# Causal attention stage: four heads per score group, one PSUM bank for turned probabilities

**Trace summary.** One profiled execution on the slowest core, in us unless ns is written; L12 is line 12 of the kernel. 1 busy time (PEld: TensorE's weight loads), 2 busy tenths in 40 slices (PEclk: granted clock), 3 DMA queues, 4 the chain that ended last, 5 costly groups with the idle time before them and its releaser, 6 DMA issues.

```text
span 659.3 us, 13678 instructions
## 1 busy us (share of the span) xinstructions
PE 612.7 (93%) x4556; PEld 488.1 (74%) x4556; DVE 469.4 (71%) x1476; ACT 386.7 (59%) x1160; POOL 284.2 (43%) x484
## 2 busy tenths in 40 slices
PE   9988879999979999989997889999999999999994
PEld 5676557878757667666676778887877888888883
DVE  2688998777967856868784687788686765555556
ACT  2487688979943548776875545655555654333221
POOL 2536676757722005544944744343463224222002
PEclk9999789999999999999999999999999999999997
DMA  8700004511040040000000000000001111000001
GB/s 246 255 1 2 1 1 94 166 32 66 1 161 1 0 177 16 2 2 2 1 2 1 1 2 2 1 1 1 2 1 50 48 49 49 2 0 1 1 1 64
DMA packets 7690, 24.84 MB, mean 38 GB/s; under 512 B 2141, under 2 KB 3101, under 8 KB 7005
## 3 DMA queue, kind: packets, MB, share of 16 engines
q1 hardware_dynamic: 7621, 23.97, 11.2%
HBM read 22.92 MB, written 1.05 MB: 36 GB/s over the span
## 4 chain that ended last, share of the span: by engine, by line
PE 69%; DVE 16%; ACT 7%; issue 6%; POOL 1%; DVEq 0%; POOLq 0%; ACTq 0%
PE bank L921 13%; PE bank L365 11%; PE bank L934 6%; PE bank L846 4%; PE bank L806 4%; PE bank L713 3%; PE bank L822 3%; PE bank L862 3%; DVE A L1454 3%; PE bank L362 2%; PE bank L406 2%; ACT A L1068 2%; ACT A L1206 2%; DVE A L1463 2%; PE bank L590 2%
## 5 line engine op out<-in xcount | busy, mean ns | idle before, releaser
L365 PE MATMUL bank<-ident,A 128*128 128x128 f32 x800 | 117.2, 280 | 14.4 <-POOL A L1906 8.3
L365 PEld LDWEIGHTS bank<-ident,A 128*128 128x128 f32 x800 | 91.5, 144 | 32.2 <-POOL A L1906 15.6
L1906 POOL TENSOR_SCALAR A<-A 128x256 f32<-128x256 f32 x128 | 83.2, 661 | 46.4 <-DVE A L1445 45.3
L1929 POOL TENSOR_SCALAR A<-A 128x256 f32<-128x256 f32 x128 | 59.3, 483 | 76.0 <-DVE A L1676 76.0
L1206 ACT ACTIVATE A<-bank,A 128x256 f32<-128x256 f32 x128 | 59.0, 473 | 56.1 <-DVE A L1682 56.1
L1929 POOL TENSOR_SCALAR A<-A,sum_d 128x128 f32<-128x128 f32 (+1 forms) x128 | 52.8, 434 | 54.4 <-DVE sum_d L1644 54.1
L921 PE MATMUL bank<-RF 128*128 128x512 f32 x288 | 67.7, 390 | 0.0
L1068 ACT ACTIVATE A<-A 128x256 f32<-128x256 f32 x128 | 63.5, 501 | 0.0
L921 PEld LDWEIGHTS bank<-RF 128*128 128x128 f32 x288 | 53.3, 188 | 10.6
L1258 ACT ACTIVATE A<-bank 128x512 f32<-128x512 f32 x32 | 19.0, 598 | 69.8 <-PE bank L921 69.8
L1187 ACT ACTIVATE A<-A,nmin_d 128x128 f32<-128x128 f32 (+1 forms) x128 | 56.4, 446 | 5.6 <-DVE nmin_d L1630 5.6
(11 more groups left out here) (185 smaller groups left out, 1511.4 us busy)
## 6 DMA issues: line engine op xcount, KB each, us to landing
MW<-moe_dram SPq DMA_DIRECT2D x8, 768.0 KB, 4.3
MW<-ffn_dram SPq DMA_DIRECT2D x3, 768.0 KB, 16.4
MW<-m_q_dram SPq DMA_DIRECT2D x2, 1024.0 KB, 7.1
MW<-m_o_dram SPq DMA_DIRECT2D x1, 2048.0 KB, 9.7
MW<-m_kcq_dram SPq DMA_DIRECT2D x2, 768.0 KB, 6.6
XT<-x_t_dram SPq DMA_DIRECT2D x2, 512.0 KB, 5.3
X<-x_dram SPq DMA_DIRECT2D x1, 1024.0 KB, 13.6
WEa<-c_sel_dram SPq DMA_DIRECT2D x1, 832.0 KB
```

Source lines behind the costliest of these rows:

```text
L365: return pe.transpose(dst, src, ident[:])
L1906: last = pool.tensor_scalar(w, w, sum_b[:, n % 4, s:s + 1], 1.0, ALU.mult, ALU.mult)
L1929: last = pool.tensor_scalar(w, w, sums[:, n % ring, s:s + 1], 1.0, ALU.mult, ALU.mult)
```

**Old kernel.**

| what | value |
|---|---|
| time, median of 3 runs (lowest to highest) | 662.65 us (658.74 to 663.8) |
| the profiled execution's own time / its span | 661.11 / 659.3 us |
| busy over the span: PE, DVE, ACT, POOL | 93%, 71%, 59%, 43% |
| score products (L713), first and last start | 244.0 and 347.3 us |
| PE busy from 250 to 350 us, four stretches of 25 us | 24.76, 22.58, 24.56, 22.35 us |
| ACT busy in the same stretches | 20.98, 18.34, 19.56, 18.29 us |
| DVE busy in the same stretches | 18.30, 17.94, 18.05, 20.47 us |
| granted TensorE clock in them | 1.00 each; 0.91 from 350 to 370 us |
| mask and row minimum (L1630), two of them per head | 353 ns mean |
| output projection, then the next queries and keys, in the chain from 293.69 us | 1.92 and 1.72 us |
| ACT copies of 128x512 from PSUM in 250 to 350 us | 12, 584 ns mean |

**Computes.**

```python
B, S, _ = hidden_states.shape          # 4, 256, 256
q, k, v = (proj(Wq), proj(Wk), proj(Wv))          # 16 heads of 16
q = q * cos + rotate_half(q) * sin
k = k * cos + rotate_half(k) * sin
scores = jnp.einsum('bhqd,bhkd->bhqk', q, k) / math.sqrt(HD)
scores = jnp.where(causal, -jnp.inf, scores)
attn = jax.nn.softmax(scores, axis=-1)
out = jnp.einsum('bhqk,bhkd->bhqd', attn, v)
out = out.transpose(0, 2, 1, 3).reshape(B, S, H)
return jnp.einsum('bsh,oh->bso', out, Wo)
```

**Patch.** Scores are made four heads at a time, one on each group of 32 rows, into banks 0 to 3; the group is issued at the end of every odd step, for the two steps behind it. Turned probabilities go to bank 4 alone, the even head at the start of a step, the odd head late in it, and DVE's copy of the even head is made in the same step, where it was one later. The products that nothing reads are gone. The rotation of the context is cut in four, one piece a step; half of the layer's statistics is taken earlier; ACT's part of the next stage comes behind its copy.

```diff
-                def scores(m):
-                    b, h = m // DP, 2 * (m % DP)
+                def scores(j):
+                    b, h = j // 4, 4 * (j % 4)
...
-                    ps = [claim((2 * m + u) % 3, (d_max, 2 * m + u + 1)) for u in range(2)]
+                    ps = [claim(u, (d_max, 4 * j + u + 1)) for u in range(4)]
                     c = 16 * (b % 2) + 4 * (h // 8) + h // 4 % 2
                     for s in range(2):
-                        for u in range(2):
-                            r = 32 * ((h + u) % 4)
+                        for u in range(4):
+                            r = 32 * u
                             last = pe.matmul(ps[u][:, s * S:s * S + (s + 1) * P], qkt[r:r + AD, c, s * P:(s + 1) * P],
                                              qkt[r:r + AD, c + 2, 0:(s + 1) * P], start=True, stop=True)
                             if s:
                                 last.then_inc(d_s, 1)
 
-                def turn(m):
-                    keep_busy(1, 3)
-                    for n in (2 * m, 2 * m + 1):
-                        ps = claim(3 + n % 2, moved(d_evd, d_eva, n))
-                        pe.wait_ge(d_norm, n + 1)
-                        for at in (0, P, 2 * P):
-                            last = transpose(ps[:, at:at + P], pd[:, n % 6, at:at + P])
-                        last.then_inc(d_pt, 1)
+                def turn(n):
+                    pe.wait_ge(d_norm, n + 1)
+                    ps = claim(4, moved(d_evd, d_eva, n))
+                    for at in (0, P, 2 * P):
+                        last = transpose(ps[:, at:at + P], pd[:, n % 6, at:at + P])
+                    last.then_inc(d_pt, 1)
...
                 for k in range(DP * B + 5):
                     b, i = k // DP, k % DP
                     T = 2 * b + 2
-                    if k < 2:
-                        keep_busy(3 + 7 * k, 5)
-                    if k + 1 < DP * B:
-                        scores(k + 1)
+                    if 2 <= k < DP * B + 2:
+                        turn(2 * (k - 2))
...
                     if 2 <= k < DP * B + 2:
-                        turn(k - 2)
+                        turn(2 * (k - 2) + 1)
                     if k >= 5 and k % 2:
                         mix((k - 5) // 2)
+                    if k % 2 and k + 1 < DP * B:
+                        scores((k + 1) // 2)
                     if k >= DP * B:
                         latent_step(k - DP * B)
...
@@ ScalarE, stage_d
                 for k in range(DP * B + 3):
-                    if k >= DP * B:
-                        latent_step(k - DP * B - 1)
...
-                        copy(ptd[:, n % 8, :], bank[3 + n % 2][:, 0:384]).then_inc(d_eva, 1)
+                        copy(ptd[:, n % 8, :], bank[4][:, 0:384]).then_inc(d_eva, 1)
+                    if k >= DP * B:
+                        latent_step(k - DP * B - 1)
                     if k < DP * B:
                         for n in (2 * k, 2 * k + 1):
                             act.wait_ge(d_max, n + 1)
...
@@ VectorE, stage_d
-                                last = dve.tensor_tensor_reduce(ns_d[:, n % 3, o:o + w], bank[n % 3][:, s * S:s * S + w],
+                                last = dve.tensor_tensor_reduce(ns_d[:, n % 3, o:o + w], bank[n % 4][:, s * S:s * S + w],
...
-                    n = 2 * (k - 3)
+                    n = 2 * (k - 2)
                     if 0 <= n < AH * B:
                         dve.wait_ge(d_pt, n + 1)
                         if n >= 8:
                             dve.wait_ge(d_av, (n - 8) // 4 + 1)
-                        dve.tensor_copy(ptd[:, n % 8, :], bank[3 + n % 2][:, 0:384]).then_inc(d_evd, 1)
+                        dve.tensor_copy(ptd[:, n % 8, :], bank[4][:, 0:384]).then_inc(d_evd, 1)
...
-                    if k == DP + 4:
-                        context_rope()
-                    if k == 3 * DP:
-                        statistics(3, 0)
+                    if DP + 4 <= k < DP + 8:
+                        context_rope(k - DP - 4)
+                    if k in (2 * DP + 4, 3 * DP):
+                        row_statistics(3, 0, k // (3 * DP))
```

More of the change, by code:

```diff
@@ L1516, in ternary_weights, with context_rope @@
                     last.then_inc(quant, 1)
-            def context_rope():
-                dve.wait_ge(ld["ctxr"], 16)
-                dve.wait_ge(ld["mrope"], 16)
+            def context_rope(piece):
                 kv, hf = KVR[:, :, 0, :], CTX // 2
-                dve.wait_ge(y_ready, 3 * TILES)
-                for s in range(2):
+                if piece == 0:
+                    dve.wait_ge(ld["ctxr"], 16)
+                    dve.wait_ge(ld["mrope"], 16)
+                    dve.wait_ge(y_ready, 3 * TILES)
+                if piece < 2:
+                    s = piece
                     dve.tensor_tensor(kv_cos[:, s::2, :], kv[:, s::2, :],
@@ L1526, in context_rope @@
                     for a in range(2):
-                        last = dve.tensor_tensor(kv_sin[:, s::2, a * hf:(a + 1) * hf], kv[:, s::2, (1 - a) * hf:(2 - a) * hf],
+                        last = dve.tensor_tensor(kv_sin[:, s::2, a * hf:(a + 1) * hf],
+                                                 kv[:, s::2, (1 - a) * hf:(2 - a) * hf],
                                                  mrope[:, 1, s, a * hf:(a + 1) * hf].unsqueeze(1).broadcast_to([P, B, hf]),
                                                  ALU.mult)
[L1530 to L1533, removed]
+                    if piece == 1:
+                        link(last)
+                    return
+                last = dve.tensor_tensor(KVR[:, :, piece - 2, :], kv_cos[:, :, :], kv_sin[:, :, :], ALU.add)
+                if piece == 3:
+                    last.then_inc(kvr_done, 1)
             def x_rest(p, banks=(6, 7)):
```

**Estimate beforehand.** The prediction took a loop through all engines, 6.6 us per two steps against 6.5, as the bound. With projections and ACT's moves it added 13 to 17 us, less 3 at the start: likeliest 675 us, range 650 to 692.

**Outcome.** The kernel now needs 3.9% more time.

The changed kernel takes 687.4 us (median of 4 runs, 685.31 to 692.15) against 663.22 us before (4 runs, 658.74 to 664.32): a ratio of 1.0388, 95% interval 1.0326 to 1.0449. It is slower by 24 us. The profiled execution took 692.15 us, with a span of 690.4 us; that was the slowest of the four, and the spans of the other three lie between 683.5 and 686.2 us. Its mean granted clock over the span, 0.938, is the lowest of the four too (the others 0.945 to 0.950), so its trace shows somewhat more of the loss than a median execution: 31 us over the profiled one before, not 24.

What follows compares the result with a forecast made beforehand.

Steps and rivals of the forecast that it cites:

- PE loses work but the time does not follow: Attention stage: PE would lose 23 us of work (13 scores, 7 unread products, 3 start), but time was expected not to follow.
- A loop through all engines, closed once in two steps: New step order: scores, minima, exponentials, copies, turns and values form a loop of 5.9 us, 6.6 with hand-overs.
- ACT's move of heads: ACT's moves of heads and values ahead of its copy: about 2 us more in each of three batches.
- eight hand-overs at an estimated 0.1 us: Passing work between engines around the loop: raises its 5.9 us to 6.6 per two steps.
- The 13 to 17 us for this loop: Attention stage: time added by the loop, the projections of each batch's last step and ACT's moves together.
- the four pairs of steps with a projection at their end: Projections of a batch's last step (1.92 and 1.72 us, 0.5 hidden) join the loop: some 7 us over four batches.
- 6.5 us for two steps now: Time of two attention steps in the kernel before, set against the new loop's 6.6 us.
- The single bank only as a link in the scores' loop: ACT's copy frees the only bank for the next even head, with which PE's next odd step begins; copy 0.49 us.
- Less the 3 us of the start: Start of the stage: dropping the unread products there saves about 3 us, subtracted from the 13 to 17 us.
- More idle PE may also cost clock: PE's clock: more idle time may lower it; no size was given.
- The other side, 641 us if PE's work set the step: Rival: copies come early enough, PE's work still sets the step, 23 us come off; faster by over 1%: chance 0.25.

**Why the prediction had the direction and missed the size.**

**What the measured outcome comes from.** The change made the kernel slower by 24 us, 663.2 to 687.4 us (3.9%), because each engine now waits for the next in a ring, with a fallen clock on top. "Turn" is the transpose of a head's divided probabilities on PE. First, the place of the scores: the groups of four heads stand last in PE's odd step. With the group moved to behind the even head's turn and nothing else touched, the kernel took 669.65 us, 1.4% over the one before instead of 3.9%; a part of that gain is the clock, which rose with it. Second, both heads' turned probabilities go through one PSUM bank. That was shown in the old kernel and not in the changed one, whose other banks are taken: with its early score pairs, turned through one bank in the new order, it took 677.8 us, 2.75% over before; with two banks and the same order 665.58 us, 0.7% over (this one also without one unread product a step, and all of those taken out alone cost 0.4%, so that does not explain its gain). Third, the clock: with unread products in PE's gaps, which held it at 1.00 from 250 to 350 us, the changed kernel took 678.97 us, 2.8% over. With one bank, score groups of four heads behind the even turn (1.4% over before) took less time than pairs there (2.75%), so four heads on four row groups seem no loss; but that comparison also has the unread products and the small moves of the change in it (the rotation of the context, the statistics, ACT's next stage), and none of these moves was run alone. The parts don't add up simply, since the waits overlap.

**PE loses work but the time does not follow: held.** The prediction took 23 us of work off PE and expected no gain. It put four heads' scores at 0.9 us against 1.7 for two pairs; the trace has 0.90. The Trainium skill, "TensorEngine Tiling (Array Packing)", Restrictions and Gotchas, has different row tiles write to different PSUM banks. So does this kernel, which takes four banks and leaves one for turning; heads that share a bank were not run. The work taken off was worth nothing: the old kernel without its unread products, some 10 us of PE work, took 662.0 against 659.9 us.

**A loop through all engines, closed once in two steps: held, and so did its links.** The prediction named scores, minima, exponentials, ACT's copy, the single bank, the even turn, and round to the next scores. In the trace after the change DVE waits 26.7 of 100 us for scores and ACT 25.4 for minima, where the first was 9.1 and the second 3.0. The even head's turn in the odd step started 0.14 us after ACT's copy had ended in all eleven odd steps from 250 to 350 us. The profile puts some of these waits down to POOL's division, but that had ended at least 0.86 us before; there it is no link of the ring. One round without a projection, at a granted clock of 1.00, took 6.98 us from even turn to even turn (327.22 to 334.20), of which 0.48 is ACT's move of heads, which the prediction counted apart: 6.5 against its 6.6. Its eight hand-overs at an estimated 0.1 us had no row; from a copy to PE they were 0.14.

**The 13 to 17 us for this loop: nearly right.** The changed kernel at a clock of 1.00 lost 2.8%, about 18 us, its added products included. The parts come out too, from the starts of the exponentials: the four pairs of steps with a projection at their end (predicted 7 us more) took 8.4 us more than before, the other eleven (predicted some 8, the moves of heads in it) 10.0. The comparison with "6.5 us for two steps now" was loose: the 104 us from the first to the last score start span 30 steps and not 32, so two steps took 6.9 us, and 6.4 in the eleven pairs without such a projection. The loop's 6.6 is without them as well, so the term stays near nothing, 0.2 us a round.

**The single bank only as a link in the scores' loop: too narrow.** With scores out of its way the bank still cost: the old kernel's score pairs with one bank were 18 us slower, and DVE waited 27.8 us for the even head's turn, against 14.1 with two banks. Even turn, DVE's copy, odd turn and ACT's copy can't overlap there, because both heads are written to the same 384 columns of that bank, and each copy must be done before the next turn. The Trainium skill, "PSUM — Partial Sum Buffer", Terms, has TensorE's write and another engine's read in the same bank and quadrant at once as an error. No run here let them overlap.

**"Less the 3 us of the start": failed.** The unread products of the first two steps were to give 3 us back. Taking all unread products out of the old kernel gave nothing (662.0 against 659.9 us), and its clock fell to 0.74 from 240 to 260 us; from start to start of the exponentials the first four steps took 16.3 us there instead of 12.3.

**"More idle PE may also cost clock", with no size in the sum: this is the step that failed most.** The granted clock fell from 1.00 to 0.81 and 0.72, and with PE's gaps filled the kernel took 678.97 us instead of 687.4, 2.8% instead of 3.9%: about 8 us (3 to 12 by the intervals). The output projection, which in these kernels stands inside the loop, took 3.41 us at low clock and 1.73 at high. Between 249 and 349 us the clock fell to its lower level six times and came back; in the trace before it did not fall there at all. The Trainium skill tells of such a case in "TensorE: Matmul & The Clock Gate", A second HAM failure mode (HAM is its name for what gates the clock): a bf16 kernel in which PE idled briefly between groups of matmuls while it cycled through PSUM banks, and the clock swung between its two levels. The trace agrees, in float32: the clock fell where new waits of 0.3 to 2.1 us stood ahead of the turns, and moving the scores alone brought it back to 0.93 and 0.83. The forecast of 675 us is near what the order and the bank alone cost (679); the 12 us that are missing are mostly the clock (8) and the start that wasn't won (3).

**The other side, 641 us if PE's work set the step: did not come.** In no run did the lighter PE bring the time down; PE was busy 81 of 100 us in the best placing of the score groups, and that still lost 1.4%.

**What to carry to other kernels.**

When work is batched (four heads for two) at the cost of a PSUM bank, write down for both orders the ring of waits that closes through that bank, with each engine's place in its own order; work taken off an engine pays nothing while such a ring sets the step. The producer that starts the next round belongs where its inputs are just free: here some 9 us (1.3 points) were lost one place too early and 16 us (2.5 points) at the step's end. And check what the profile names as the end of a wait against the times of the others that it also waited for: here POOL, which it named, had been done for 0.86 us or more. Last, a new wait on PE is priced twice, once as the wait and once as the lower clock of the work around it, so the sum needs a term for both.

**What the runs showed of the hardware.**

- TensorE's granted clock changed with the order of the waits, with the same instructions or fewer. The old kernel's stage without unread products kept 1.00 in three stretches of 20 us and 0.91 in a fourth with the old order, where PE was busy 17.8 to 19.1 us of each 20; after the change, busy 77% and 83% of two stretches of 50 us, it had 0.81 and 0.72. Since slow products count as busy for longer, the busy share hides that loss: PE's busy time over the whole span even rose, from 612.7 to 616.5 us, with less work to do.
- A transpose that waited for a copy of ACT or DVE to free its bank started 0.14 to 0.15 us after the end of that copy, in all 25 such waits (over 0.15 us) of the trace after the change from 250 to 350 us.
- Scores of 16 rows in float32: on four row groups 16 matmul instructions of the profile took 0.90 us, on two row groups 8 took 0.85 us, both at full clock. Four groups gave 1.9 times the rate of two.
